# Delta rule: decay and key products of the prepared chunk made between the solution's steps

## The chip, the cores and the metric

The kernel runs on one core of a Trainium2 chip. The metric is the device time of one execution in microseconds (us); lower is better. The engines are TensorE (PE: matmuls; PEld: its weight loads), VectorE (DVE), ScalarE (ACT), GpSimd (POOL) and SyncE (SP), which issues the DMA transfers. Each runs its own list of instructions in order, and they wait for one another through semaphores.

## The reference

Four sublayers on 2 x 1024 tokens of 512 features, each as `x = x + f(layernorm(x))`: a gated delta rule (6 heads of 64), a feed-forward net with 4-bit weights, latent attention (16 heads), and a feed-forward net with 2:4 sparsity. The change lies in the first, whose core is this recurrence over the tokens:

```python
def step(S, inputs):
    q_t, k_t, v_t, g_t, b_t = inputs
    S = S * jnp.exp(g_t)[..., None, None]
    kv = jnp.einsum('bhk,bhkv->bhv', k_t, S)
    u = b_t[..., None] * (v_t - kv)
    S = S + jnp.einsum('bhk,bhv->bhkv', k_t, u)
    o_t = jnp.einsum('bhk,bhkv->bhv', q_t * scale, S)
    return (S, o_t)
```

q and k are divided by their norms. The outputs are normalised, gated and projected, and added to x.

## The kernel before

`project_front` makes q, k and v. `delta_rule` then goes through each sequence in 8 chunks (c = 0 to 7) of 128 tokens, both sequences and all six heads at once: 12 pairs of sequence and head, worked on in three groups of four (f = 0 to 2), each a bank of 128 x 512. Inside a chunk the recurrence is a triangular system. Its matrix is made from key products and decays; its four 32 x 32 diagonal blocks are inverted on GpSimd, and the rest of the solution comes in three steps.

Each of the four compute engines has its own order of work, written out by hand in a loop over c. In iteration c the chunk c is solved and its state carried on, the output of chunk c - 1 is finished, and the chunk `ahead` = c + 2 is prepared (for c up to 5). Names that matter here:

- `off_blocks(c)` (TensorE, L1168): products with the inverted diagonal blocks. It needs them back from DRAM (`dr_diag<-blocks_t`).
- `refine_solution(c, 0..2)`: TensorE multiplies (L1190), VectorE subtracts into z (L1600), one group at a time. Then `apply_blocks` (TensorE, L1199) and `copy_solution` (ScalarE, L1409).
- Of the chunk ahead: `sum_keys` (VectorE, L1546 to L1555), `norm_logs` (ScalarE), `norms` (VectorE, L1508 to L1565), `values_and_keys` (VectorE, L1574 and L1576, four instructions); `decays_between` (TensorE, L1126 and L1128), which writes banks that `values_and_keys` reads and so waits for it, `exponent_of_decays` (ScalarE, L1376), `decay_columns` (ScalarE, L1346); `key_products` (TensorE, L1141) and `key_blocks` (VectorE, L1590, 24 instructions), which multiplies products by decays. The third group of key products takes the banks of the first again and waits for its key blocks.
- Of the output of chunk c - 1: `turn_output` (TensorE, L1274), `split_output` (ScalarE), `low_output` (VectorE, L1700), `project_output(c - 1, b)` for the two sequences b (TensorE, L73 to L75), `add_output` (VectorE, L1707).
- Carrying on: `turn_carried` (TensorE, L1212), `copy_carried` (ScalarE, L1416), `carry_state` (TensorE, L1227), `corrected_values` (VectorE, L1609), `outputs`, `gate_output`, `add_to_state`, `decay_state`, `add_state`.
- SP fetches the finished key blocks of chunk c + 2 (L963), then stores the inverse of chunk c + 1 when GpSimd has it (L975), then gives GpSimd the blocks of c + 2 (L969) and brings the inverse of c + 1 to its place (L983).
- GpSimd (L1052 and L1057) inverts one chunk's blocks in 31 pairs of instructions, then waits for those of the next.

Of the kernel before, what the change touches and what calls it, by code (L numbers as in the profile page):

```python
# [449 lines left out]
CHUNKS = SEQ // CHUNK  # L450
# [368 lines left out]
def delta_rule(nc, stream, ident, mask, hidden, qkv, beta, decay, eye, w_out, token_norm, fp4, codes, scales,  # L819
# [11 lines left out]
    with Scope(nc, "dr", give_back=True) as s:  # L831
# [72 lines left out]
        def both_of_four(ap, f):  # L904

            return ap[:, :, 4 * f:4 * f + 4, :]
# [158 lines left out]
        def _(pe):  # L1065
# [106 lines left out]
            def refine_solution(c, step):  # L1172
                source = z if step else rhs[:, c % 3]
                if step == 0:
                    pe.wait_ge(kv_done, 4 * c + 4)
                for f in range(FOURS):
                    if step == 0:
                        if f == 0 and c:
                            pe.wait_ge(state_done, 6 * c)
                        pe.wait_ge(m_done, 9 * c + 3 * f + 3)  # L1180
                    if step == 1:
                        pe.wait_ge(z_done, 9 * c + (2, 3, 3)[f])
                        if f == 2 and c:
                            pe.wait_ge(o_lo_done, 2 * c - 1)
                    if step == 2:
                        pe.wait_ge(z_done, 9 * c + 4 + f)
                        if f == 0 and c:
                            pe.wait_ge(o_lo_done, 2 * c)
                    for j in range(4):
                        last = pe.matmul(banks[Z_BANKS[step][f]][:, j * P:(j + 1) * P], m_t[:, 4 * f + j, :],  # L1190
                                         source[:, :, 4 * f + j, :], start=True, stop=True)
                    last.then_inc(z_ps, 1)

            def apply_blocks(c):
                pe.wait_ge(diag_t_in, 16 * QUARTERS * (c + 1))
                for f in range(FOURS):
                    pe.wait_ge(z_done, 9 * c + 7 + f)
                    for j in range(4):
                        last = pe.matmul(banks[Y_BANKS[f]][:, j * P:(j + 1) * P], diag_t[:, 4 * f + j, :],  # L1199
                                         z[:, :, 4 * f + j, :], start=True, stop=True)  # L1200
                    last.then_inc(y_ps, 1)
# [101 lines left out]
            for c in range(CHUNKS):  # L1303
                ahead = c + 2 if c + 2 < CHUNKS else None
                if ahead:
                    turn_queries(ahead)
                off_blocks(c)
                if ahead:
                    turn_keys_values(ahead)
                refine_solution(c, 0)  # L1310
                if c:
                    turn_output(c - 1)
                refine_solution(c, 1)
                refine_solution(c, 2)
                apply_blocks(c)
                if c:
                    project_output(c - 1, 0)
                if ahead:
                    decays_between(ahead)
                    key_products(ahead)  # L1320
                turn_carried(c, ahead)
                if c:
                    project_output(c - 1, 1)
                carry_state(c, ahead)
                if ahead:
                    turn_decayed_queries(ahead, c)
                outputs(c)
                if c != LAST:
                    add_to_state(c, ahead)
# [5 lines left out]
        def _(act):  # L1335
# [29 lines left out]
            def norm_logs(c):  # L1365
                act.wait_ge(summed, 3 * c + 3)
                act.activation(norm[:], sums[:], ACT.Ln).then_inc(logs_done, 1)
                act.wait_ge(logs_done, c + 1)
                act.activation(norm[:], norm[:], ACT.Exp, scale=-0.5).then_inc(norm_done, 1)
# [36 lines left out]
            def copy_solution(c):  # L1406
                for f in range(FOURS):
                    act.wait_ge(y_ps, FOURS * c + f + 1)
                    act.copy(both_of_four(z, f), bank_of_both(Y_BANKS[f])).then_inc(y_done, 1)  # L1409
# [53 lines left out]
            for c in range(CHUNKS):  # L1463
                ahead = c + 2 if c + 2 < CHUNKS else None
                if ahead:
                    square_queries(ahead)
                copy_off_blocks(c, 0)
                copy_off_blocks(c, 1)
                if c:
                    output_logs(c - 1)  # L1470
                copy_off_blocks(c, 2)
                if ahead:
                    square_keys(ahead)
                if c:
                    split_output(c - 1)
                if ahead:
                    norm_logs(ahead)
                copy_solution(c)
                if ahead:
                    exponent_of_decays(ahead)  # L1480
                    if ahead + 1 < CHUNKS:
                        decay_columns(ahead + 1)
                copy_carried(c)
                if ahead:
                    copy_queries(ahead)
                if c != LAST:
                    square_outputs(c)
                    turn_blocks(c + 1)
# [8 lines left out]
        def _(dve):  # L1497
# [266 lines left out]
            for c in range(CHUNKS):  # L1764
                ahead = c + 2 if c + 2 < CHUNKS else None
                if ahead:
                    decay_queries(ahead)
                if c:
                    output_sums(c - 1)
                if ahead:  # L1770
                    sum_queries(ahead)
                if c:
                    normalise_output(c - 1)
                if ahead:
                    for b in range(BATCH):
                        decay_keys(ahead, b)
                refine_solution(c, 0)
                if c:
                    low_output(c - 1)
                refine_solution(c, 1)  # L1780
                if ahead:
                    sum_keys(ahead)
                refine_solution(c, 2)
                if ahead:
                    norms(ahead)
                    values_and_keys(ahead)
                if c == CHUNKS - 1:
                    first_codes(0, (0, 1, 2))
                if c:
                    add_output(c - 1, 0)  # L1790
                if c >= 2:
                    token_stats(c - 2)
                if c == CHUNKS - 2:
                    token_moments(dve, token_norm, EARLY, 2 * SUB, 0)
                if ahead:
                    key_blocks(ahead)
                if c:
                    add_output(c - 1, 1)
                corrected_values(c)
                if c != LAST:  # L1800
                    gate_output(c)
                    decay_state(c)
                    add_state(c)
# [1280 lines left out]
```

## Time and profile before

| | us |
|---|---|
| median of 3 runs (lowest, highest) | 2779.55 (2772.53, 2780.12) |
| profiled execution | 2775.25 |
| its span | 2773.5 |
| TensorE, VectorE, ScalarE, GpSimd busy | 2623.4, 1653.6, 883.1, 380.4 |

The span is what the trace covers, from the first instruction to the last. The page cuts it into 40 slices of 69 us; the delta rule fills some five and a half of them, from about 165 to 558 us. The page's shares are means over four sublayers with different limits, so they say little of this stage; in it, GpSimd is busy in the largest share of its time, and nowhere else in the kernel is it busy at length. In the stretches below, the granted clock is TensorE's, as a share of 2.4 GHz: 1.00 is all of it, and where the lower level of 1.2 GHz was granted for a part the mean is less.

### The profile page before, as it was taken

The numbers are of one execution on the slowest core, as the hardware profiler recorded it, in microseconds if no ns is written. First come the engines' busy times: TensorE is split into PE (matmuls) and PEld (weight loads), VectorE is DVE, ScalarE is ACT, GpSimd is POOL, SyncE is SP. The second block draws the span as 40 slices with busy tenths as digits, with TensorE's granted clock in tenths as the row PEclk, the third lists the DMA queues.
The fourth block names the chain that finished last, engine by engine and source line by source line (L and its number), as shares of the span: only waits on it lengthen the run. The fifth ranks groups of instructions, "written<-read, shape, count | busy, mean of one in ns | idle before, by whom it ended". The sixth has DMA issues, their size and how long they took to land. (4 is left out here: it accounts for less than half of the span.)

```text
span 2773.5 us, 34337 instructions
## 1 busy us (share of the span) xinstructions
PE 2623.4 (95%) x12650; PEld 1956.6 (71%) x12650; DVE 1653.6 (60%) x2474; ACT 883.1 (32%) x1342; POOL 380.4 (14%) x676
## 2 busy tenths in 40 slices
PE   8966988789999999999999989999999989999998
PEld 7845777778888888888888863333333678888886
DVE  6887787664444444544454377777776465655554
ACT  3343443231111111121112135666656322222221
POOL 0027787300000000000000022222210100000000
PEclk9988999899999999999999998999999999999999
DMA  2343232210000000000000024222220001000001
GB/s 92 102 137 76 56 80 53 50 46 23 24 23 23 23 23 23 23 23 23 23 23 23 1 54 73 71 73 70 73 81 32 31 16 47 30 31 15 15 16 46
DMA packets 104218, 122.32 MB, mean 44 GB/s; under 512 B 47454, under 2 KB 80478, under 8 KB 102438
## 3 DMA queue, kind: packets, MB, share of 16 engines
q1 hardware_dynamic: 104102, 120.79, 15.4%
q8 instruction: 71, 1.16, 0.2%
q14 instruction: 45, 0.37, 0.0%
HBM read 88.26 MB, written 24.64 MB: 41 GB/s over the span
## 5 line engine op out<-in xcount | busy, mean ns | idle before, releaser
L2282 DVE TENSOR_REDUCE att_top<-att_scores 128x1 f32<-128x1024 f32 x256 | 312.3, 1224 | 128.6 <-PE att_scores L2442 128.5
L296 DVE TENSOR_TENSOR fp_hidden<-fp_gelu,fp_up 128x512 f32<-128x512 f32 x128 | 88.1, 688 | 440.8 <-PE fp_up L75 377.8
L2155 ACT ACTIVATE att_probs<-att_scores 128x1024 f32<-128x1024 f32 x256 | 262.3, 1025 | 189.7 <-PE att_scores L2467 187.9
L2482 PE MATMUL att_out<-att_probs,att_padded 128*64 128x512 f32 x1024 | 269.0, 615 | 2.9 <-issue 2.8
L278 DVE TENSOR_TENSOR k_stream<-k_stream,fp_down 128x512 f32<-128x512 f32 x256 | 175.3, 685 | 84.0 <-PE fp_down L75 80.6
L356 ACT ACTIVATE fp_gelu<-fp_gate 128x512 f32<-128x512 f32 x128 | 76.3, 596 | 420.0 <-PE fp_gate L75 419.2
L73 PE MATMUL fp_gate<-fp_feat_hi,fp_w_hi 128*128 128x512 f32 x512 | 200.6, 392 | 3.8 <-DVE fp_feat_lo L266 3.8
L74 PE MATMUL fp_gate<-fp_feat_lo,fp_w_hi 128*128 128x512 f32 x512 | 200.1, 391 | 0.0
L75 PE MATMUL fp_gate<-fp_feat_hi,fp_w_lo 128*128 128x512 f32 x512 | 199.9, 391 | 0.0
L73 PE MATMUL fp_down<-fp_w_hi,fp_h_hi 128*128 128x512 f32 x512 | 199.3, 389 | 0.0
L75 PE MATMUL fp_up<-fp_feat_hi,fp_w_lo 128*128 128x512 f32 x512 | 199.2, 389 | 0.0
L74 PE MATMUL fp_up<-fp_feat_lo,fp_w_hi 128*128 128x512 f32 x512 | 199.2, 389 | 0.0
L73 PE MATMUL fp_up<-fp_feat_hi,fp_w_hi 128*128 128x512 f32 x512 | 199.2, 389 | 0.0
L74 PE MATMUL fp_down<-fp_w_lo,fp_h_hi 128*128 128x512 f32 x512 | 199.2, 389 | 0.0
L75 PE MATMUL fp_down<-fp_w_hi,fp_h_lo 128*128 128x512 f32 x512 | 199.2, 389 | 0.0
L2467 PEld LDWEIGHTS att_scores<-att_stacks 64*128 64x128 f32 x512 | 48.0, 184 | 187.0 <-issue 109.2
L2793 DVE TENSOR_TENSOR la_values<-la_values,sp_up 128x512 f32<-128x512 f32 x64 | 43.9, 688 | 213.6 <-PE sp_up L75 212.6
L133 POOL TENSOR_TENSOR k_rstd<-k_var,k_power 128x8 f32<-128x8 f32 (+1 forms) x7 | 10.2, 1461 | 1130.1 <-DVE k_var L126 1130.0
L341 ACT CAST fp_w_hi<-f_weight 128x1536 fp32r<-128x1536 f32 x32 | 47.3, 1480 | 289.9 <-DVE f_weight L172 279.6
L1057 POOL TENSOR_TENSOR f_blocks<-f_blocks,dr_base_tmp 48x31 f32<-48x31 f32 (+21 forms) x248 | 133.2, 537 | 19.4
L2467 PE MATMUL att_scores<-att_stacks 64*128 64x512 f32 x512 | 127.7, 497 | 2.3 <-DVE att_top L2282 1.6
L1052 POOL TENSOR_TENSOR dr_base_tmp<-f_blocks 48x31 f32<-48x31 f32 (+21 forms) x248 | 119.1, 480 | 66.4 <-DMA f_blocks<-blocks_l 47.3
(339 smaller groups left out, 5570.9 us busy)
## 6 DMA issues: line engine op xcount, KB each, us to landing
f_early<-codes SPq DMA_DIRECT2D x16, 768.0 KB
f_early<-scales SPq DMA_DIRECT2D x16, 768.0 KB
att_stacks<-rotated SPq DMA_DIRECT2D x96, 128.0 KB
la_values<-w_sparse SPq DMA_DIRECT2D x10, 1024.0 KB, 4.8
f_early<-qkv SPq DMA_DIRECT2D x14, 576.0 KB, 6.0
att_stacks<-rotated SPq DMA_DIRECT2D x96, 64.0 KB
k_stream<-hidden SPq DMA_DIRECT2D x16, 256.0 KB, 4.5
att_stacks<-att_rot_hi SPq DMA_DIRECT2D x64, 64.0 KB
```

Of the source, the lines that this page charges most:

```text
L73: pe.matmul(out, w_hi, x_hi, start=start, stop=False)
L74: pe.matmul(out, w_hi, x_lo, start=False, stop=False)
L75: return pe.matmul(out, w_lo, x_hi, start=False, stop=stop)
L278: dve.tensor_tensor(tile, tile, down_ps[j][:], ALU.add).then_inc(added, 1)
L296: dve.tensor_tensor(hidden[:, c, :], gelu[:, c, :], up_ps[c][:], ALU.mult).then_inc(product_done, 1)
L356: act.activation(gelu[:, c, :], gate_ps[c][:], ACT.Gelu_apprx_tanh).then_inc(gelu_done, 1)
L1052: pool.tensor_tensor(update, base_l[rows, j, j + 1:].unsqueeze(2).broadcast_to(shape), base_t[rows, j, 0:done].unsqueeze(1).broadcast_to(s ...
L1057: pool.tensor_tensor(target, target, update, ALU.subtract).then_inc(base_step, 1)
L2155: act.activation(probs[:, tile % PROBS, :], key_bank(tile)[:], ACT.Exp).then_inc(exp_done, 1)
L2282: dve.tensor_reduce(top[g % 2][:, STACK + t:STACK + t + 1], query_bank(tile)[:], AX.XY, ALU.max, negate=True).then_inc(max_done, 1)
L2467: last = pe.matmul(key_bank(tile)[:, half, :], k_stack[j][rows, t * P:(t + 1) * P], q_stack[j][rows, half * TB:(half + 1) * TB], start=Tru ...
L2482: last = pe.matmul(out[rows, :], padded[:, g % 2, t, :], probs[:, t, half * TB:(half + 1) * TB], start=t == 0, stop=t == T - 1)
```

## The change

Pieces of work change places inside the iterations 0 to 5, on three engines. On TensorE `decays_between(ahead)` moves ahead of the third step, and `key_products(ahead)` ahead of `apply_blocks` and `project_output(c - 1, 0)`. On ScalarE `exponent_of_decays(ahead)` moves ahead of `copy_solution`. On VectorE `sum_keys(ahead)` moves ahead of `low_output` and the second step, `norms` and `values_and_keys` ahead of the third, and `key_blocks` ahead of the additions to the stream. SP and GpSimd keep their orders.

```diff
@@ TensorE @@
                 refine_solution(c, 1)
-                refine_solution(c, 2)
-                apply_blocks(c)
-                if c:
-                    project_output(c - 1, 0)
                 if ahead:
                     decays_between(ahead)
+                refine_solution(c, 2)
+                if ahead:
                     key_products(ahead)
+                apply_blocks(c)
+                if c:
+                    project_output(c - 1, 0)
                 turn_carried(c, ahead)
@@ ScalarE @@
                     norm_logs(ahead)
+                    exponent_of_decays(ahead)
                 copy_solution(c)
-                if ahead:
-                    exponent_of_decays(ahead)
-                    if ahead + 1 < CHUNKS:
-                        decay_columns(ahead + 1)
+                if ahead and ahead + 1 < CHUNKS:
+                    decay_columns(ahead + 1)
@@ VectorE @@
                 refine_solution(c, 0)
+                if ahead:
+                    sum_keys(ahead)
                 if c:
                     low_output(c - 1)
                 refine_solution(c, 1)
                 if ahead:
-                    sum_keys(ahead)
+                    norms(ahead)
+                    values_and_keys(ahead)
                 refine_solution(c, 2)
                 if ahead:
-                    norms(ahead)
-                    values_and_keys(ahead)
+                    key_blocks(ahead)
...
-                if ahead:
-                    key_blocks(ahead)
                 if c:
                     add_output(c - 1, 1)
```

TensorE in iteration 1, from the first step on, before. `dr_z,dr_m_t` are steps 1 and 2, `dr_diag_t` is apply_blocks, L73 to L75 the output's projection, `dr_g_cols` and `dr_shut` the decays, `f_early` the key products, `k_ident,dr_z` turn_carried:

```order
L1190 MATMUL dr_bank<-dr_z,dr_m_t 128x128 x24
L1199 MATMUL dr_bank<-dr_z,dr_diag_t 128x128 x12
L73 MATMUL dr_bank<-dr_w_hi,dr_o_hi 128x512
L74 MATMUL dr_bank<-dr_w_lo,dr_o_hi 128x512
L75 MATMUL dr_bank<-dr_w_hi,dr_o_lo 128x512
...
L1126 MATMUL dr_bank<-dr_g_cols,l_mask 128x512
L1128 MATMUL dr_bank<-dr_shut,dr_before_r 128x512
...
L1141 MATMUL dr_bank<-f_early 128x256 x12
L1212 MATMUL dr_bank<-k_ident,dr_z 128x128 x6
```

The same place now:

```order
L1190 MATMUL dr_bank<-dr_z,dr_m_t 128x128 x12
L1126 MATMUL dr_bank<-dr_g_cols,l_mask 128x512
L1128 MATMUL dr_bank<-dr_shut,dr_before_r 128x512
...
L1190 MATMUL dr_bank<-dr_z,dr_m_t 128x128 x12
L1141 MATMUL dr_bank<-f_early 128x256 x12
L1199 MATMUL dr_bank<-dr_z,dr_diag_t 128x128 x12
L73 MATMUL dr_bank<-dr_w_hi,dr_o_hi 128x512
L74 MATMUL dr_bank<-dr_w_lo,dr_o_hi 128x512
L75 MATMUL dr_bank<-dr_w_hi,dr_o_lo 128x512
...
L1212 MATMUL dr_bank<-k_ident,dr_z 128x128 x6
```

The decays stand between the second and the third step, the key products between the third step and apply_blocks.

VectorE in iteration 1 from the first step on, before (`dr_z` a step's three subtractions, `dr_o_lo` low_output, `dr_sums` to `dr_k_weight` sum_keys, `dr_correction` the first of norms):

```order
L1600 TENSOR_TENSOR dr_z<-dr_rhs,dr_bank 128x2x256 x3
L1700 TENSOR_TENSOR dr_o_lo<-dr_bank,dr_o_hi 128x384 x2
L1600 TENSOR_TENSOR dr_z<-dr_rhs,dr_bank 128x2x256 x3
L1546 TENSOR_REDUCE dr_sums<-dr_square 128x12
L1549 TENSOR_SCALAR dr_sums<-dr_sums 128x24
...
L1555 TENSOR_TENSOR dr_k_weight<-dr_weight,dr_e_all 128x12
L1600 TENSOR_TENSOR dr_z<-dr_rhs,dr_bank 128x2x256 x3
L1508 TENSOR_TENSOR dr_correction<-dr_norm 128x24
```

The same place now, on to the key blocks (`f_weight`):

```order
L1600 TENSOR_TENSOR dr_z<-dr_rhs,dr_bank 128x2x256 x3
L1546 TENSOR_REDUCE dr_sums<-dr_square 128x12
...
L1555 TENSOR_TENSOR dr_k_weight<-dr_weight,dr_e_all 128x12
L1700 TENSOR_TENSOR dr_o_lo<-dr_bank,dr_o_hi 128x384 x2
L1600 TENSOR_TENSOR dr_z<-dr_rhs,dr_bank 128x2x256 x3
L1508 TENSOR_TENSOR dr_correction<-dr_norm 128x24
...
L1576 TENSOR_TENSOR dr_k_d<-dr_bank,dr_k_weight 128x384
L1600 TENSOR_TENSOR dr_z<-dr_rhs,dr_bank 128x2x256 x3
L1590 SCALAR_TENSOR_TENSOR f_weight<-dr_bank,dr_weight,dr_att 128x128 x2
```

sum_keys stands ahead of low_output, norms and values_and_keys ahead of the third step, and the key blocks right behind it.

## Rows read from the trace of the kernel before

**Rows 1.** Timeline, GpSimd: start, us, instruction, idle before and releaser.

```profile
263.67 0.23 POOL L1052 TENSOR_TENSOR dr_base_tmp<-f_blocks 48x31 f32<-48x31 f32 x1 [6.20 <-DMA f_blocks<-blocks_l]
...
304.64 0.24 POOL L1052 TENSOR_TENSOR dr_base_tmp<-f_blocks 48x31 f32<-48x31 f32 x1 [3.58 <-DMA f_blocks<-blocks_l]
...
470.02 0.24 POOL L1052 TENSOR_TENSOR dr_base_tmp<-f_blocks 48x31 f32<-48x31 f32 x1 [3.73 <-DMA f_blocks<-blocks_l]
...
507.43 0.25 POOL L1057 TENSOR_TENSOR f_blocks<-f_blocks,dr_base_tmp 48x31 f32<-48x31 f32 x1
```

**Rows 2.** Timeline, TensorE, off_blocks of chunks 2, 3, 4 and 7.

```profile
307.45 4.47 PE L1168 MATMUL dr_bank<-f_weight,dr_diag 128*128 128x128 f32 x24 [2.85 <-DMA dr_diag<-blocks_t]
...
348.22 2.94 PE L1168 MATMUL dr_bank<-f_weight,dr_diag 128*128 128x128 f32 x24 [0.79 <-DMA dr_diag<-blocks_t]
...
389.72 4.57 PE L1168 MATMUL dr_bank<-f_weight,dr_diag 128*128 128x128 f32 x24 [2.48 <-DMA dr_diag<-blocks_t]
...
514.07 5.49 PE L1168 MATMUL dr_bank<-f_weight,dr_diag 128*128 128x128 f32 x24 [10.27 <-DMA dr_diag<-blocks_t]
```

**Rows 3.** Timeline, SP's queue: the fetches of the key blocks of chunks 2, 4, 7.

```profile
256.93 1.86 SPq L963 DMA_DIRECT2D blocks_l<-f_weight  x4
...
338.93 1.87 SPq L963 DMA_DIRECT2D blocks_l<-f_weight  x4
...
462.11 1.88 SPq L963 DMA_DIRECT2D blocks_l<-f_weight  x4
```

**Rows 4.** Timeline, VectorE, iteration 2 and the start of 3.

```profile
315.82 1.87 DVE L1600 TENSOR_TENSOR dr_z<-dr_rhs,dr_bank 128x512 f32<-128x512 f32 x3
...
320.12 0.69 DVE L1600 TENSOR_TENSOR dr_z<-dr_rhs,dr_bank 128x512 f32<-128x512 f32 x1 [0.20 <-PE dr_bank L1190]
320.73 0.95 DVE L1546 TENSOR_REDUCE dr_sums<-dr_square 128x12 f32<-128x768 f32 x1
...
322.80 1.88 DVE L1600 TENSOR_TENSOR dr_z<-dr_rhs,dr_bank 128x512 f32<-128x512 f32 x3
324.59 0.33 DVE L1508 TENSOR_TENSOR dr_correction<-dr_norm 128x24 f32<-128x24 f32 x1
...
327.16 0.55 DVE L1576 TENSOR_TENSOR dr_k_d<-dr_bank,dr_k_weight 128x384 f32<-128x384 f32 x1
...
333.13 0.61 DVE L1590 SCALAR_TENSOR_TENSOR f_weight<-dr_bank,dr_weight,dr_att 128x128 f32<-128x128 f32 x2 [2.49 <-PE dr_bank L1141]
...
340.23 1.12 DVE L1609 TENSOR_TENSOR dr_x_m<-dr_z,dr_bank 128x384 f32<-128x384 f32 x2
...
355.83 1.27 DVE L1600 TENSOR_TENSOR dr_z<-dr_rhs,dr_bank 128x512 f32<-128x512 f32 x2
```

**Rows 5.** Timeline, TensorE, iteration 2; the last is step 0 of iteration 3.

```profile
323.63 2.92 PE L1199 MATMUL dr_bank<-dr_z,dr_diag_t 128*128 128x128 f32 x24 [0.86 <-DVE dr_z L1600]
...
328.49 1.02 PE L1126 MATMUL dr_bank<-dr_g_cols,l_mask 128*128 128x512 f32 x2
...
331.85 2.00 PE L1141 MATMUL dr_bank<-f_early 64*128 64x256 f32 x16
...
336.47 0.85 PE L1212 MATMUL dr_bank<-k_ident,dr_z 128*128 128x128 f32 x6
...
339.26 1.50 PE L1227 MATMUL dr_bank<-dr_state,dr_w_t 128*128 128x128 f32 x12
...
352.31 2.84 PE L1190 MATMUL dr_bank<-dr_rhs,dr_m_t 128*128 128x128 f32 x24
```

**Rows 6.** Timeline, ScalarE, iteration 2.

```profile
331.96 0.60 ACT L1376 ACTIVATE dr_att<-dr_bank 128x512 f32<-128x512 f32 x1 [0.49 <-PE dr_bank L1128]
332.45 3.60 ACT L1346 ACTIVATE dr_g_cols<-l_mask,da_decay 128x128 f32<-128x128 f32 x12
```

**Rows 7.** Stretches from one off_blocks to the next; granted clock third from the end.

```profile
265.09:307.45 42.36, 36.34 (x268) 31.52 (x268) 33.45 (x82) 18.93 (x46) 33.69 (x67) 1.00 0.33 77
307.45:348.22 40.77, 38.00 (x267) 33.16 (x267) 30.95 (x74) 17.98 (x43) 32.45 (x61) 0.96 0.30 73
```

More of the change, by code:

```diff
@@ L1313, in _ @@
                 refine_solution(c, 1)
+                if ahead:
+                    decays_between(ahead)
                 refine_solution(c, 2)
+                if ahead:
+                    key_products(ahead)
                 apply_blocks(c)
@@ L1317, in _ @@
                     project_output(c - 1, 0)
-                if ahead:
-                    decays_between(ahead)
-                    key_products(ahead)
                 turn_carried(c, ahead)
@@ L1777, in _ @@
                 refine_solution(c, 0)
+                if ahead:
+                    sum_keys(ahead)
                 if c:
@@ L1794, in _ @@
                     token_moments(dve, token_norm, EARLY, 2 * SUB, 0)
-                if ahead:
-                    key_blocks(ahead)
                 if c:
```

## The prediction

> **What bounds the kernel now.** The page gives a busy TensorE (95%), but the change touches one stage of some 390 us, the delta rule at 165 to 558 us, so I left the page's shares and read the timeline of that stage, engine by engine, from the engine that waits.
>
> First GpSimd [rows 1]. It inverts the blocks of one chunk after another. The row of each first step names what it waited for, the transfer of the next blocks, and the idle time in it is 3.6 to 3.7 us where the loop runs evenly. Chunk 3 starts at 304.64, chunk 7 at 470.02: 41.35 us per chunk over four chunks. The inversion of chunk 7 takes 507.68 - 470.02 = 37.66 us, the rest is the hand-over by transfers.
>
> Then TensorE [rows 2]. off_blocks(c) needs the inverse of chunk c, and its rows say that it waited 2.85, 0.79 and 2.48 us for that transfer in chunks 2, 3 and 4, and 10.27 us in chunk 7. So at every chunk TensorE arrives first and GpSimd sets the time, but by 0.8 to 2.9 us only. That is the whole slack of the instruction chain.
>
> Last the other input of GpSimd, the blocks of chunk c + 2, which SP fetches when key_blocks is done on VectorE [rows 3]. For chunk 2 that fetch was issued at 256.93 and the inversion began at 263.67, after an idle of 6.20 instead of 3.6: here the fetch was the late one, and it takes 6.74 from fetch to start. For chunk 4, 338.93 + 6.74 = 345.67 against a start at 345.43: no slack. For chunk 7, 462.11 + 6.74 = 468.85 against 470.02: a slack of 1.17. So two loops stand within a few us of each other: GpSimd at 41.35, and the fetches, which also come each (462.11 - 256.93) / 5 = 41.04 us.
>
> The profiled execution took 2775.25 us (span 2773.5 and 1.75 around it); the median of the runs is 2779.55, 4.30 above.
>
> **The change part by part.** SP and GpSimd keep their order. VectorE, ScalarE and TensorE issue the same instructions in another order in iterations 0 to 5; nothing is added. What changes is who stands in line behind whom. I follow iteration 2 from its first solution step to the next one's [rows 4, 5].
>
> *sum_keys between step 0 and step 1.* Its five small instructions take 322.80 - 320.73 = 2.07. Before, they ran while TensorE computed step 2. Now low_output and step 1 stand behind them on VectorE, and TensorE's step 1 waits for both. Step 0's start to step 1's end was 320.12 + 0.69 - 315.82 = 4.99; the wait of 0.20 in it goes; with 2.07 it is 6.86.
>
> *norms and values_and_keys before step 2, decays_between before step 2.* TensorE's step 2 now stands behind decays_between, which waits for values_and_keys, since it writes the banks that this reads. From step 1's end: norms and the first batch 327.16 + 0.55 - 324.59 = 3.12, less 0.09 that overlaps; 0.15 from VectorE's end to TensorE's start (step 2's first subtraction ends near 323.48, apply_blocks starts 323.63); decays 331.85 - 328.49 = 3.36; step 2 itself 2.84, as the same 24 records take; the last subtraction 0.73. Sum 10.11. Before, step 2's subtractions ended 322.80 + 1.88 - 320.81 = 3.87 after step 1. So the solution ends 8.3 us later than before.
>
> *key_products before apply_blocks, key_blocks right behind step 2.* The first products pass under the last subtraction, 0 to 0.4 later; I take 0.2. So key_blocks starts 6.86 + 10.11 + 0.2 = 17.2 after step 0, where it was 333.13 - 315.82 = 17.3. The edit that should bring the blocks earlier brings them at the same moment: what the wait of VectorE for products gave back, the longer chain took.
>
> *apply_blocks and project_output(c - 1, 0) behind key_products.* These were 328.49 - 323.63 = 4.86 of TensorE's time, before the products and beside VectorE's work. Now they stand between the products and turn_carried, project_output(c - 1, 1) and carry_state, which start at 336.47 and 339.26 [rows 5], and corrected_values waits for carry_state. key_blocks' start to corrected_values was 340.23 - 333.13 = 7.10; it becomes 11.9. VectorE's additions to the stream and key_blocks end before that and hide in it. ScalarE's 3.60 of decay columns [rows 6] now follow copy_solution and end just as carry_state could start: late next, but covered.
>
> *From corrected_values to the next step 0*: 355.83 - 340.23 = 15.60, unchanged.
>
> *The exponents ahead of copy_solution on ScalarE*: they take 0.60 each [rows 6] and the copies now come later than they: nothing.
>
> Cycle: 17.2 + 11.9 + 15.6 = 44.7 us, where the fetches came each 41.04 and GpSimd needs 41.35. So the chain of instructions becomes the bound. Over the five cycles from chunk 2's fetch to chunk 7's: 5 x (44.7 - 41.04) = 18.3 later, less the slack 1.17, and in iteration 0, which has no output of an earlier chunk, about 0.7 is won. That is 16.4 at the start of GpSimd's last inversion. Behind it nothing is moved: TensorE's wait of 10.27 in chunk 7 takes up whatever TensorE itself was late beyond that, so the end moves by GpSimd's delay.
>
> *The clock.* TensorE now waits about 0.73 + 3.03 + 0.15 = 3.9 us before decays_between in each of six iterations. In the rows of before, off_blocks took 4.47 and 4.57 behind waits of 2.85 and 2.48, and 2.94 behind 0.79 [rows 2]; the stretch with the 4.47 has a granted clock of 0.96, the one before it 1.00 [rows 7], so part of the matmuls ran at 1.2 GHz instead of 2.4. Now the work behind the wait is decays and step 2, on the chain. The price is between 0 and 1.63 for each of six; as some of the low stretch can fall into the wait itself and off_blocks is spared its own, I take 0.5, so 3. Together 19.4.
>
> The Trainium skill says the same of a kernel that alternates short bursts with waits ("TensorE: Matmul & The Clock Gate", section "HAM oscillation"): the clock falls again at each such wait, not once. By this rule the full price is paid each time, and this speaks against the change. The trace agrees where the wait was long, with 4.47 against 2.94.
>
> Forecast: 2775.25 + 19.4 = 2794.7 in the state of the profile, 2799.0 on the median. I say 2797.
>
> **The rivals.**
> *Still hidden.* The moved pieces overlap better than my sum, and the cycle stays under 41.35. For it: key_blocks starts no later than before, and TensorE has 0.8 to 2.9 slack. Against it: 4.86 of TensorE's work passes from beside VectorE to behind it, and nothing of VectorE's is moved out of the way. It decides at a cycle of 41.35. Then the only gain is chunk 2's fetch, at most 6.20 - 3.6 = 2.6: 2772.7 to 2775.3, 2777 to 2780 on the median: not slower.
> *Chain, but at full clock.* Cycle of 44.7 or somewhat less, 43.5 if the small waits inside vanish too: 5 x 2.46 - 1.9 = 10.4 to 16.4, so 2785.7 to 2791.7, 2790 to 2796 on the median.
> *Every wait pays the clock in full.* 16.4 + 6 x 1.63 = 26.2: 2801.4, 2806 on the median.
> *Faster by more than 0.3%.* It would need GpSimd's own cycle of 41.35 to shrink, but its 37.66 of work and its transfers are untouched. Nothing in the rows speaks for it but a scatter of 7.6 us between the three runs.
>
> **How the numbers follow.** Forecast (part of the clock paid) 0.40, full clock 0.27, price in full 0.18, hidden 0.12, faster 0.03. A difference within 0.3% (8.3 us) can't be told from none here. Slower takes the three chain cases but for their lowest tail: 0.83. Same 0.14, faster 0.03. Range: from 2784, which leaves out the hidden case and nothing of the chain cases, to 2808, a little above the full price.
>
> **What would show it.** GpSimd's waits for blocks_l grow from 3.6 to some 6.5 in chunks 3 to 7, and the fetches of SP come each 44 to 46 us. TensorE's wait for the inverse at off_blocks vanishes in chunks 3 to 6; a new one of 3 to 4.5 us appears before decays_between, released by VectorE's values_and_keys. key_blocks follows the third subtraction at once. corrected_values starts near 12 us behind key_blocks. Granted clock of the stage falls below 0.95. I am wrong if off_blocks still waits for the transfer in every chunk, or if the fetches keep 41 us.

## The result and the profile after

The changed kernel takes 2814.65 us (median of 6 runs, 2808.96 to 2817.81), the kernel before 2778.10 beside it. The ratio is 1.0131, with a 95% interval of 1.0116 to 1.0147: slower by 36.6 us. The forecast was 2797 (2784 to 2808), so the sign was right, the size was half, and the time lies above the range. The profiled execution took 2813.18 us with a span of 2811.4, where before had 2775.25 and 2773.5; the span grew by 37.9 us. TensorE was busy for 2641.2 us (before 2623.4) for the same 12650 matmuls.

First the engine that sets the stage. Timeline of the changed kernel, GpSimd's first step for chunks 2, 3 and 7 and its last instruction (start, us, instruction, idle before it and releaser):

```profile
267.74 0.23 POOL L1052 TENSOR_TENSOR dr_base_tmp<-f_blocks 48x31 f32<-48x31 f32 x1 [10.18 <-DMA f_blocks<-blocks_l]
...
318.66 0.24 POOL L1052 TENSOR_TENSOR dr_base_tmp<-f_blocks 48x31 f32<-48x31 f32 x1 [13.78 <-DMA f_blocks<-blocks_l]
...
510.68 0.24 POOL L1052 TENSOR_TENSOR dr_base_tmp<-f_blocks 48x31 f32<-48x31 f32 x1 [10.09 <-DMA f_blocks<-blocks_l]
...
548.37 0.25 POOL L1057 TENSOR_TENSOR f_blocks<-f_blocks,dr_base_tmp 48x31 f32<-48x31 f32 x1
```

These answer to [rows 1]. GpSimd waited 3.6 to 3.7 us where the loop ran evenly and now waits 10 to 14 us at every chunk from 2 on. Its last instruction ends 40.94 us later (548.62 against 507.68). Between there and the end of the span 3.0 us are regained; 0.99 of them is off_blocks of the last chunk, 4.50 long in place of 5.49.

The fetches that it waits for, SP's queue, chunks 2, 3, 5 and 7:

```profile
261.19 1.86 SPq L963 DMA_DIRECT2D blocks_l<-f_weight  x4
312.48 1.87 SPq L963 DMA_DIRECT2D blocks_l<-f_weight  x4
...
408.79 1.87 SPq L963 DMA_DIRECT2D blocks_l<-f_weight  x4
...
504.40 1.87 SPq L963 DMA_DIRECT2D blocks_l<-f_weight  x4
```

[Rows 3] had 256.93 and 462.11. The first fetch is 4.26 us late, the second already 16.4 (296.12 before), the last 42.3: (504.40 - 261.19) / 5 = 48.64 us per chunk, where I had forecast 44.7. TensorE, for its part, no longer waits for the inverse in chunks 1 to 6: off_blocks of chunks 0 to 2 and 7 (against [rows 2]):

```profile
227.71 5.49 PE L1168 MATMUL dr_bank<-f_weight,dr_diag 128*128 128x128 f32 x24 [22.49 <-DMA dr_diag<-blocks_t]
...
276.77 2.84 PE L1168 MATMUL dr_bank<-f_weight,dr_diag 128*128 128x128 f32 x24
...
325.63 2.84 PE L1168 MATMUL dr_bank<-f_weight,dr_diag 128*128 128x128 f32 x24
...
554.85 4.50 PE L1168 MATMUL dr_bank<-f_weight,dr_diag 128*128 128x128 f32 x24 [7.47 <-DMA dr_diag<-blocks_t]
```

So the chain of instructions has taken the place of GpSimd as the bound. Where in the chain do the 48 us lie? VectorE of iteration 3 and the start of iteration 4, the counterpart of [rows 4]:

```profile
383.26 1.87 DVE L1600 TENSOR_TENSOR dr_z<-dr_rhs,dr_bank 128x512 f32<-128x512 f32 x3
385.05 0.94 DVE L1546 TENSOR_REDUCE dr_sums<-dr_square 128x12 f32<-128x768 f32 x1
386.02 0.51 DVE L1549 TENSOR_SCALAR dr_sums<-dr_sums 128x24 f32<-128x24 f32 x1
...
387.44 1.01 DVE L1700 TENSOR_TENSOR dr_o_lo<-dr_bank,dr_o_hi 128x384 fp32r<-128x384 f32 x2
388.38 1.87 DVE L1600 TENSOR_TENSOR dr_z<-dr_rhs,dr_bank 128x512 f32<-128x512 f32 x3
...
392.40 0.56 DVE L1574 TENSOR_TENSOR dr_rhs<-dr_bank,dr_inv_norm 128x384 f32<-128x384 f32 x1
...
400.03 0.69 DVE L1600 TENSOR_TENSOR dr_z<-dr_rhs,dr_bank 128x512 f32<-128x512 f32 x1 [5.69 <-PE dr_bank L1190]
...
402.99 0.61 DVE L1590 SCALAR_TENSOR_TENSOR f_weight<-dr_bank,dr_weight,dr_att 128x128 f32<-128x128 f32 x2 [0.48 <-PE dr_bank L1141]
...
414.90 1.13 DVE L1609 TENSOR_TENSOR dr_x_m<-dr_z,dr_bank 128x384 f32<-128x384 f32 x2
...
431.57 1.87 DVE L1600 TENSOR_TENSOR dr_z<-dr_rhs,dr_bank 128x512 f32<-128x512 f32 x3
```

TensorE between the second and the third step, same iteration:

```profile
388.14 1.13 PE L1190 MATMUL dr_bank<-dr_z,dr_m_t 128*128 128x128 f32 x8 [0.15 <-DVE dr_o_lo L1700]
393.57 2.04 PE L1126 MATMUL dr_bank<-dr_g_cols,l_mask 128*128 128x512 f32 x2 [4.30 <-DVE dr_k_d L1576]
394.62 1.42 PE L1128 MATMUL dr_bank<-dr_shut,dr_before_r 128*128 128x512 f32 x1
395.84 1.91 PE L1126 MATMUL dr_bank<-dr_g_cols,l_mask 128*128 128x512 f32 x2
396.76 1.26 PE L1128 MATMUL dr_bank<-dr_shut,dr_before_r 128*128 128x512 f32 x1
397.85 1.02 PE L1126 MATMUL dr_bank<-dr_g_cols,l_mask 128*128 128x512 f32 x2
398.31 0.80 PE L1128 MATMUL dr_bank<-dr_shut,dr_before_r 128*128 128x512 f32 x1
398.94 2.84 PE L1190 MATMUL dr_bank<-dr_z,dr_m_t 128*128 128x128 f32 x24
```

And the granted clock of the wait, of the decays and of what follows (windows; the columns are the stretch, its us, busy time and count of PE, PEld, DVE, ACT, POOL, the clock, the DMA share and GB/s):

```profile
390.00:393.57 3.57, 0.00 (x1) 0.03 (x1) 3.40 (x10) 0.00 (x0) 3.18 (x6) 0.62 0.00 0
393.57:398.94 5.37, 5.37 (x9) 2.65 (x10) 0.78 (x2) 1.19 (x2) 4.66 (x10) 0.62 0.00 0
398.94:404.00 5.06, 4.77 (x41) 4.11 (x39) 3.08 (x7) 0.60 (x1) 4.28 (x11) 1.00 0.01 3
```

The wait stands where it was foretold, with 4.30 us for the 3.9 of the sum. Behind it the first four decay rows take up to twice their time (2.04 and 1.42 us; the last pair takes 1.02, as in [rows 5], and 0.80), since most of their matmuls ran at 1.2 GHz, not 2.4. The decays take 398.94 - 393.57 = 5.37 us in place of 3.36.

Laid out over the iterations 1 to 4, from one first step to the next:

| stretch | before | forecast | after |
|---|---|---|---|
| step 0 start to step 1 end | 5.0 | 6.86 | 7.0 |
| step 1 end to decays start | | 3.18 | 3.1 to 3.4 |
| decays | 3.36 | 3.36 + 0.5 | 6.06, 5.45, 5.37, 5.02 |
| step 2 to first key block | | 3.8 | 4.05 |
| step 0 start to first key block | 17.1 to 17.7 | 17.2 + 0.5 | 20.3, 19.9, 19.7, 19.5 |
| first key block to corrected_values | 7.1 | 11.9 | 11.9 |
| corrected_values to next step 0 | 15.6 to 18.4 | 15.6 | 16.3 to 16.7 |
| cycle | 40.0 to 43.2 | 44.7 + 0.5 | 48.9, 48.0, 48.3, 47.6 |

### The profile page after: what moved, and what is told of

Read it like the earlier page. It is cut to its first block and busy times, and to the rows that moved or that the text cites. A ratio compares the mean times of both kernels' runs of the same rounds, so it can differ in the third digit from the quotient of the medians.

```text
span 2811.4 us, 34337 instructions
## 1 busy us (share of the span) xinstructions
PE 2641.2 (94%) x12650; PEld 1966.9 (70%) x12650; DVE 1659.4 (59%) x2474; ACT 881.9 (31%) x1342; POOL 379.9 (14%) x676
## 5 line engine op out<-in xcount | busy, mean ns | idle before, releaser
L73 PE MATMUL fp_gate<-fp_feat_hi,fp_w_hi 128*128 128x512 f32 x512 | 200.3, 391 | 4.2 <-DVE fp_feat_lo L266 4.2
L75 PE MATMUL fp_gate<-fp_feat_hi,fp_w_lo 128*128 128x512 f32 x512 | 199.7, 390 | 0.0
L73 PE MATMUL fp_down<-fp_w_hi,fp_h_hi 128*128 128x512 f32 x512 | 199.3, 389 | 0.0
L75 PE MATMUL fp_up<-fp_feat_hi,fp_w_lo 128*128 128x512 f32 x512 | 199.2, 389 | 0.0
L75 PE MATMUL fp_down<-fp_w_hi,fp_h_lo 128*128 128x512 f32 x512 | 199.2, 389 | 0.0
L73 PE MATMUL fp_up<-fp_feat_hi,fp_w_hi 128*128 128x512 f32 x512 | 199.2, 389 | 0.0
L2467 PEld LDWEIGHTS att_scores<-att_stacks 64*128 64x128 f32 x512 | 47.9, 184 | 187.0 <-issue 110.0
L341 ACT CAST fp_w_hi<-f_weight 128x1536 fp32r<-128x1536 f32 x32 | 47.3, 1480 | 288.9 <-DVE f_weight L172 279.6
L1057 POOL TENSOR_TENSOR f_blocks<-f_blocks,dr_base_tmp 48x31 f32<-48x31 f32 (+21 forms) x248 | 133.0, 536 | 19.4
```

Source lines behind the costliest of these rows:

```text
L73: pe.matmul(out, w_hi, x_hi, start=start, stop=False)
L75: return pe.matmul(out, w_lo, x_hi, start=False, stop=stop)
L1057: pool.tensor_tensor(target, target, update, ALU.subtract).then_inc(base_step, 1)
L2467: last = pe.matmul(key_bank(tile)[:, half, :], k_stack[j][rows, t * P:(t + 1) * P], q_stack[j][rows, half * TB:(half + 1) * TB], start=Tru ...
```

## The experiments

Each was timed beside the kernel before, whose median was 2775.10 to 2777.08 us there and 2778.10 beside the changed kernel; so between two kernels that were not timed together, a difference is good to some 3 us. "Cycle" is the time from one iteration's first step to the next one's, in the middle of the loop.

**The wait filled.** Is the low clock the price, or only a sign of the wait? The changed kernel with matmuls of no use in the wait before the decays, into a bank that is free once low_output is done:

```diff
+            def keep_busy(c):
+                if c:
+                    pe.wait_ge(o_lo_done, 2 * c)
+                for _ in range(FILL):    # 14
+                    pe.matmul(banks[1][:], before_r[:], shut[:].rearrange("p h t -> p (h t)"), start=True, stop=True)
...
+                    keep_busy(c)
                     decays_between(ahead)
```

> The changed kernel, with 14 extra matmuls of 128x512 (of constants, into a bank that nobody reads before it is written again) on TensorE where it waits 4.30 us before decays_between. Output unchanged. In the changed kernel decays_between takes 5.37 us from its start to step 2 where it took 3.36 before the change. If the half clock behind the wait is the part of the loss that my sum lacked, the granted clock of the stage rises, decays take about 3.4 again, the cycle of the fetches falls from 48.3 to some 46 us and the kernel by 10 to 14 us, to about 2802. If the clock is a bystander, the time stays within 3 us of 2814, or rises by what the extra matmuls delay.

Measured: 2803.79 us, ratio 1.0100 (1.0084 to 1.0117). TensorE of this kernel, iteration 3; L1136 is the filler, L1127 and L1129 the decays, L1197 the third step:

```profile
380.58 3.44 PE L1136 MATMUL dr_bank<-dr_shut,dr_before_r 128*128 128x512 f32 x14
385.15 1.10 PE L1127 MATMUL dr_bank<-dr_g_cols,l_mask 128*128 128x512 f32 x2 [1.12 <-DVE dr_k_d L1584]
...
387.87 0.80 PE L1129 MATMUL dr_bank<-dr_shut,dr_before_r 128*128 128x512 f32 x1
388.50 2.84 PE L1197 MATMUL dr_bank<-dr_z,dr_m_t 128*128 128x128 f32 x24
```

The decays take 3.35 in every iteration, and the cycle is 46.2 instead of 48.2. Of the 36.6 us, 10.9 are gone by the two medians, 7.9 if each kernel is taken against the kernel before beside it. VectorE's part is as late as before, so this is the clock alone.

**The decays back behind the third step,** VectorE's and ScalarE's moves and the key products as in the change:

```diff
                 refine_solution(c, 1)
-                if ahead:
-                    decays_between(ahead)
                 refine_solution(c, 2)
                 if ahead:
+                    decays_between(ahead)
                     key_products(ahead)
```

> The changed kernel, with decays_between alone moved back behind step 2 on TensorE; VectorE and ScalarE as changed, key_products still ahead of apply_blocks and project_output. If the wait for values_and_keys ahead of step 2 on TensorE is what costs (first theory), the cycle falls to GpSimd's 41.35 and the time to 2775 to 2781. If the work put behind key_products costs as I summed it (apply and project, 4.86 of each cycle: the rival), the cycle stays at 44 or more and the time above 2793.

Measured: 2787.89 us, ratio 1.0043 (1.0029 to 1.0057), cycle 43.5. TensorE, iteration 3:

```profile
378.10 1.10 PE L1126 MATMUL dr_bank<-dr_g_cols,l_mask 128*128 128x512 f32 x2 [1.58 <-DVE dr_k_d L1575]
```

The third step now fills most of the wait: the decays start 1.6 us after it, take 3.4 us again, and the first key block comes 15.1 us after step 0. So 24 to 27 of the 36.6 us hang on where TensorE's decays stand. The rest goes with the key products: 11.9 from key blocks to corrected_values is unchanged. The time lies between what the two theories had (2775 to 2781, above 2793): both costs are there.

**Apply and project ahead of the key products:**

```diff
                 refine_solution(c, 2)
-                if ahead:
-                    key_products(ahead)
                 apply_blocks(c)
                 if c:
                     project_output(c - 1, 0)
+                if ahead:
+                    key_products(ahead)
```

> The changed kernel, with apply_blocks and project_output(c - 1, 0) again ahead of key_products on TensorE; decays_between stays ahead of step 2. By the rival (apply and project behind the products lengthen the way to carry_state) the cycle falls by up to 4.9 us and the time by up to 29, to 2785 to 2795. By the first theory the wait before decays stays, key_blocks starts 4.9 later and corrected_values no earlier, since VectorE's 24 key blocks then stand in its way: 2814 to 2824.

Measured: 2818.45 us, ratio 1.0161 (1.0144 to 1.0178), cycle 47.3 to 50.1. The key blocks come 24.0 to 25.5 after step 0 (19.5 to 20.3 in the change) and corrected_values mostly 8.6 after them (11.9). One stretch loses 4.7 us, the other gives 3.3 back: the 4.86 us of apply and project are on the chain on either side of the products, because the making of the decay differences, which they used to cover, is over by then.

**sum_keys back behind the second step** (change otherwise whole), and **sum_keys moved alone** (before otherwise):

```diff
                 refine_solution(c, 0)
-                if ahead:
-                    sum_keys(ahead)
                 if c:
                     low_output(c - 1)
                 refine_solution(c, 1)
                 if ahead:
+                    sum_keys(ahead)
                     norms(ahead)
```

> The changed kernel, with sum_keys moved behind step 1 on VectorE (ahead of norms). If sum_keys ahead of low_output and step 1 costs its own 2.07 to 2.39 us in each cycle, the time falls by 12, to 2802. If it only changes sides (step 1 ends 2 earlier, but norms starts no earlier, as it now has sum_keys and the logarithm on ScalarE ahead of it), the time stays at 2814, or rises by up to 4.

> The kernel before with sum_keys alone moved ahead of low_output and step 1 on VectorE. By my sum step 1 ends 2.07 later, but step 2 then has nothing of sum_keys ahead of it and is bound by TensorE; the chain grows by about 1 and stays under GpSimd's cycle: 0 to +4 us. If the piece costs its full 2.07 to 2.4 in each cycle and there is no slack: +10 to +14.

Measured: 2825.33 us, ratio 1.0182 (1.0164 to 1.0200) for the first, 2777.08 us, ratio 1.0001 (0.9992 to 1.0011) for the second. In the change, moving sum_keys early is a help of 11 to 14 us. Neither expectation (2802; 2814, or up to 4 more) had that: back in its old place it stands in the wait ahead of the decays, which grows to 6.19 us in iteration 3. Alone it costs the first two steps 1.5 to 2 us and the start of the key blocks up to 1.1, and nothing of it reaches the end.

**The two main parts, each alone on the kernel before.** First the decays, row norms and decay differences ahead of the third step; then the key products ahead of apply and project, the key blocks ahead of the additions to the stream, the exponents ahead of the copies:

```diff
                 refine_solution(c, 1)
+                if ahead:
+                    decays_between(ahead)
                 refine_solution(c, 2)
...
-                    decays_between(ahead)
```

```diff
                 refine_solution(c, 2)
-                apply_blocks(c)
-                if c:
-                    project_output(c - 1, 0)
                 if ahead:
                     decays_between(ahead)
                     key_products(ahead)
+                apply_blocks(c)
+                if c:
+                    project_output(c - 1, 0)
```

> The kernel before with one part of the change alone: TensorE's decay sums stand ahead of step 2, and VectorE's row norms and decay differences with them; key products, key blocks, the output's correction and the exponents stay where they were. Theory (a new wait of TensorE, its price in clock on top): decay sums at 5 to 6 us from their start to step 2 in place of 3.4, the stretch from step 2 to corrected_values longer by these 5 to 6 us, the rest of the iteration as before: an iteration of 44.6 us at full clock to 47.9, +20 to +45 us. Rival (only the two parts together lengthen the chain, since VectorE was early enough for one): under +10 us.

> The kernel before with the other part alone: the key products stand ahead of the blocks' application and the projection on TensorE, the key blocks ahead of the output's correction on VectorE, the exponents ahead of the copy of the solution on ScalarE; the decay sums stay behind step 2. Theory (parts add): what the chain gains or loses here is the difference between the changed kernel and the one with the decays alone; the 1.3 us of key products and the blocks' 3 us in front of the application, an iteration of 42.4 to 44.3 us against 41.2, +5 to +20 us. Rival (the corrected values come 4.9 us later by the projection behind them only, and the inversion had that much room): within 3 us of the kernel before.

Measured: 2825.96 us, ratio 1.0169 (1.0146 to 1.0191), and 2821.12 us, ratio 1.0155 (1.0136 to 1.0174). That is 48.9 and 44.0 us above the kernel before. I had 20 to 45 for the first and 5 to 20 for the second, so the first missed by a little and the second clearly. Both parts with sum_keys in its old place are the kernel of 2825.33 us above, 50.2 over its kernel before. So the second part adds next to nothing to the first, and it is the early sum_keys that lets the whole change cost less (36.6). TensorE of the second kernel, iteration 3, shows why:

```profile
385.31 5.62 PE L1190 MATMUL dr_bank<-dr_z,dr_m_t 128*128 128x128 f32 x48
395.95 2.05 PE L1126 MATMUL dr_bank<-dr_g_cols,l_mask 128*128 128x512 f32 x2 [5.01 <-DVE dr_k_d L1576]
397.00 1.42 PE L1128 MATMUL dr_bank<-dr_shut,dr_before_r 128*128 128x512 f32 x1
```

and of the first:

```profile
392.20 2.05 PE L1126 MATMUL dr_bank<-dr_g_cols,l_mask 128*128 128x512 f32 x2 [6.14 <-DVE dr_k_d L1577]
```

In the kernel before, apply and project (323.63 to 328.49) fill exactly the time in which VectorE makes the decay differences; the decays follow without a wait in [rows 5]. Either part takes that filling away. What is left is the same uncovered wait of 5 to 6 us with the same slow decays behind it, and the 4.86 us on the chain besides. The kernel with both parts pays it once.

**GpSimd's inversion cut** from 31 steps to 1 in the kernel before, in the changed one, and in the changed one with the filler. These kernels leave most of the inversion out, so their output is not the reference's; all transfers stay:

```diff
-                for j in range(BASE - 1):
+                for j in range(1):
```

> The kernel before with GpSimd's inversions cut to the first of 31 steps for each chunk (the solution is then not the right one; the instructions of the other engines are all there). It shows the cycle of the instruction chain by itself. If GpSimd sets the pace before the change and the chain has the 1 to 3 us of slack that I read, the fetches come each 38 to 40 us instead of 41.04. If the chain and not GpSimd already set it, they stay at 41.

> The changed kernel with the same cut. If after the change the chain of TensorE and VectorE sets the pace by itself, the fetches still come each 47 to 48.5 us, as they do with the inversions. If GpSimd and its hand-over are still part of the loop, they come clearly faster, below 46. Small VectorE instructions that take 0.17 to 0.55 beside GpSimd's should take 0.17 throughout, if GpSimd's work is what stretches them.

> The changed kernel with two edits at once: 14 matmuls of no use ahead of the decay sums (the wait for VectorE filled), and GpSimd's inversion cut from 31 steps to 1 (the inverse is then not the reference's). Alone the first gave 46.2 us per iteration and the second 44.8, against 48.2. Theory (clock and GpSimd's company are two separate prices that add): 42.5 us per iteration, about 2765 to 2775 us. Rival (they are one price, each removed by either): 44 us or more, 2780 or above.

Measured: 2744.98 us (two runs; ratio 0.9890, 0.9872 to 0.9908), 2782.46 (1.0027, 1.0016 to 1.0038) and 2772.42 (0.9983, 0.9974 to 0.9993). The cycles are 38.70, 44.2 to 45.4, and 42.51 in each iteration. This takes the chain apart. The chain of before needs 38.70 when GpSimd does next to nothing, less than the 41.35 of GpSimd. The changed kernel loses 3.4 us of its 48.2 though GpSimd no longer bounds it, so GpSimd costs something merely by running. And filler and cut together give 42.51, where 48.2 less 2.0 less 3.4 is 42.8: the two prices are separate and add.

By stretches, the 3.4 are 0.65 up to the end of step 1, 1.1 from there to the decays and 1.8 from corrected_values to the next step 0; the decays are as slow as in the changed kernel (5.0 to 6.2 in iterations 1 to 5). What is longer there is seen in VectorE's groups, 200 to 500 us, each shape apart (busy us, mean ns of one). The changed kernel:

```profile
L1590 DVE SCALAR_TENSOR_TENSOR f_weight<-dr_bank,dr_weight,dr_att 128x128 f32<-128x128 f32 x70 | 21.1, 344 | 2.9 <-PE dr_bank L1141 2.9
...
L1658 DVE TENSOR_TENSOR dr_o_n<-dr_o_n,dr_o_norm 128x384 f32<-128x384 f32 x10 | 9.2, 954 | 0.2
...
L1549 DVE TENSOR_SCALAR dr_sums<-dr_sums 128x24 f32<-128x24 f32 x6 | 3.0, 500 | 0.2
L1510 DVE SCALAR_TENSOR_TENSOR dr_correction<-dr_correction,dr_sums 128x24 f32<-128x24 f32 x6 | 3.0, 492 | 0.2
```

The same with the inversion cut:

```profile
L1590 DVE SCALAR_TENSOR_TENSOR f_weight<-dr_bank,dr_weight,dr_att 128x128 f32<-128x128 f32 x75 | 22.6, 343 | 2.9 <-PE dr_bank L1141 2.9
...
L1658 DVE TENSOR_TENSOR dr_o_n<-dr_o_n,dr_o_norm 128x384 f32<-128x384 f32 x12 | 6.2, 555 | 0.2
...
L1510 DVE SCALAR_TENSOR_TENSOR dr_correction<-dr_correction,dr_sums 128x24 f32<-128x24 f32 x6 | 1.1, 183 | 0.2
...
L1549 DVE TENSOR_SCALAR dr_sums<-dr_sums 128x24 f32<-128x24 f32 x6 | 1.1, 178 | 0.2
```

Some small instructions take 0.5 us instead of 0.18; the key blocks, which read a bank of products, take 0.34 in both. In the kernel before, with its inversion, L1549, L1510 and L1658 took 310, 183 and 852 ns, so it paid less for GpSimd's company than the changed kernel did.

**Was there slack?** The kernel before with the blocks of chunk c + 2 given to GpSimd ahead of the store of the inverse of c + 1 on SP (the fetch stands ahead of both in any case), and the kernel before with the whole change in iteration 3 alone:

```diff
-                take_inverse(given, base_t, base_done, blocks_t, t_out, diag_in)
                 if taken is not None:
                     place_blocks(taken)
+                take_inverse(given, base_t, base_done, blocks_t, t_out, diag_in)
```

> The kernel before, with one change on SP: the blocks of chunk c + 2 go to GpSimd's buffer ahead of the wait for the inverse of chunk c + 1, not behind it (the buffer has two halves). GpSimd's idle time of 3.6 to 4.8 us between chunks should shrink. If GpSimd's cycle of 41.35 is the bound and the chain by itself needs 39 to 40, the stage gains 1 to 2 us in each of five or six cycles: 2768 to 2773 against 2778. If the chain has no slack, nothing: within 2 us.

> The kernel before with the whole change in iteration 3 alone, the other iterations as they were. Theory (no slack anywhere: every iteration's chain sets the next): iteration 3 becomes longer by 6 to 7.5 us and the end of the span by as much, 2781 to 2784 us. Rival (the 1 to 3 us of slack that my prediction took off): +4 to +5 us. Second rival (GpSimd's idle time between inversions takes it up): under +3 us.

Measured: 2779.33 us, ratio 1.0011 (1.0002 to 1.0020), and 2784.55 us, ratio 1.0025 (1.0015 to 1.0036). The first, SP's fetch and GpSimd of chunk 5:

```profile
384.03 1.87 SPq L963 DMA_DIRECT2D blocks_l<-f_weight  x4
...
390.19 0.23 POOL L1052 TENSOR_TENSOR dr_base_tmp<-f_blocks 48x31 f32<-48x31 f32 x1 [3.49 <-DMA f_blocks<-blocks_l]
```

and TensorE:

```profile
394.18 2.95 PE L1168 MATMUL dr_bank<-f_weight,dr_diag 128*128 128x128 f32 x24 [1.67 <-DMA dr_diag<-blocks_t]
```

GpSimd's idle time stays at 3.5, and it now starts 6.2 us after the fetch in each of the chunks 4 to 7, where it was 6.5 to 9.0 before. So what it waits for is the fetch, and with it the key blocks, while TensorE waits 1.67 us for the inverse. The two wait for each other: the loop runs from the inversion of a chunk through its off_blocks and the key blocks of the chunk two further on to their fetch, and back to GpSimd. So handing over earlier gives nothing: 41.08 us per chunk from 3 to 7 for 41.35, and no shorter time. It may also be why the kernel before had so little slack though its chain by itself needs only 38.70; that is argued and not tested. The second, GpSimd of chunks 5 and 6:

```profile
389.42 0.24 POOL L1053 TENSOR_TENSOR dr_base_tmp<-f_blocks 48x31 f32<-48x31 f32 x1 [4.97 <-DMA f_blocks<-blocks_l]
437.30 0.23 POOL L1053 TENSOR_TENSOR dr_base_tmp<-f_blocks 48x31 f32<-48x31 f32 x1 [10.34 <-DMA f_blocks<-blocks_l]
```

This iteration takes 47.9 us and the inversions after it are late by 8.5 us where 1.7 was there before it (387.71 and 428.79 before): 6.8 for one changed iteration, 7.5 on the medians (2784.55 against 2777.08). That is the cycle of the changed kernel less that of GpSimd, 48.2 - 41.35 = 6.9. The price is paid per iteration, and beyond GpSimd's own cycle the loop absorbs none of it. The expectation had 6 to 7.5 us.

No order tried beats the one before. What an order can win lies in the chain, and GpSimd's 41.35 us hide the chain there; the 1.1% of the cut inversion shows where time is to be had.

## Why the size was wrong

The mechanism held in the main, and three terms of the sum did not.

1. *The bound changes from GpSimd to the chain.* Right: off_blocks waits for the inverse in no chunk between 1 and 6, GpSimd waits for its blocks in all. The signs that I had named for it were too small: waits of 6.5 us and fetches each 44 to 46, where 10 to 14 and 48.6 came.
2. *sum_keys ahead of the second step, 6.86.* 7.0. Right.
3. *A new wait of 3.9 before the decays, released by the decay differences.* 4.30 in iteration 3, 26.0 us in six. Right.
4. *Key blocks to corrected_values 11.9.* 11.91, to the digit; its part of the loss, 4.8 per cycle, is the largest.
5. *The clock, bounds 0 to 1.63 per iteration, 0.5 taken.* This step failed. The decays took 6.18, 6.06, 5.45, 5.37, 5.02 and 5.02 in the six iterations for 3.36 (3.44 in iteration 0): 1.7 to 2.7 each, 12.9 in all, where I put 3 and my rival of the full price had 9.8. The upper bound came from off_blocks with 4.57 behind a wait of 2.48. It wasn't one: [rows 2] also hold 5.49 behind 10.27, 2.55 above 2.94, and the new wait of 4.3 us is longer than those that the bound was read from. Nor does the length of a wait give the price by itself: off_blocks took 2.95 behind 2.89 in the kernel with sum_keys moved alone, and 5.49 behind 3.28 in the one with the change in iteration 3. Taking 0.5 because some of the low stretch could fall into the wait was a guess; the windows show 0.62 in the wait and 0.62 over the decays. The Trainium skill ("TensorE: Matmul & The Clock Gate", section "HAM oscillation") has the price paid at each such wait and not once, and all six iterations agree. I had quoted the rule and then weighed it at 0.18.
6. *From corrected_values to the next first step 15.60, unchanged.* Failed: 16.3 to 16.7. I took the shortest of the four in iterations 1 to 4, one without a long wait of TensorE in it. With the inversion cut the same stretch is 14.63 in either kernel. So the remainder comes with GpSimd's work beside VectorE; why it is larger in the changed kernel is not shown. This is 0.85 per cycle, 3.4 in four.
7. *Iteration 0.* The first fetch is 4.26 later. 1.60 of it is older than the change (off_blocks of chunk 0 started at 227.71 for 226.85 and took 5.49 for 4.47, and step 0 followed 1.60 later). The other 2.66 is the clock in the decays (2.74), so of the 0.7 to be won 0.1 came. What also failed stands behind it. I had the decay columns end "just as carry_state could start: late next, but covered". They are covered only where project_output is there, and iteration 0 has none. TensorE there, and ScalarE:

```profile
262.28 0.87 PE L1212 MATMUL dr_bank<-k_ident,dr_z 128*128 128x128 f32 x6 [0.68 <-ACT dr_z L1410]
266.15 2.93 PE L1227 MATMUL dr_bank<-dr_state,dr_w_t 128*128 128x128 f32 x12 [3.00 <-ACT dr_w_t L1417]
```

```profile
262.12 3.61 ACT L1347 ACTIVATE dr_g_cols<-l_mask,da_decay 128x128 f32<-128x128 f32 x12
265.64 0.83 ACT L1417 COPY dr_w_t<-dr_bank 128x384 f32<-128x384 f32 x2
```

   carry_state waits 3.00 (0.24 before) for the copy that stands behind the decay columns, and then takes 2.93 where it took 1.60: 4.1 more. My 11.9 for this iteration had room for part of it, since it held a projection that iteration 0 lacks; the stretches measured 12.52 for the 11.9 and 18.46 for the 15.60.
8. *Slack 1.17 at the last chunk.* The fetch is 42.29 later and GpSimd's start 40.66, so it was 1.63. Near enough.

The sum with what was measured: first fetch 4.3; from it to the second 12.1 (51.29 for 39.19); four more cycles of 47.98 for 41.50, 25.9; less 1.6: 40.7 at GpSimd's last inversion, where I had 16.4 to 19.4. Of the 21.3 that the 19.4 lacks, 9.9 is clock in the decays (12.9 less the 3). 6.3 lies between corrected_values and the next step 0: 2.9 behind iteration 0 and 3.4 in the four after it. 2.7 is the way from step 0 to the key blocks in iterations 1 to 5, some 0.5 above 17.2 each with the clock taken off. 1.6 is the late start, 0.6 the gain that did not come, and 0.7 the way from key blocks to corrected_values, nearly all in iteration 0; the larger slack takes 0.5 back. The other way round, from the cut kernels: without GpSimd the change costs 42.51 - 38.70 = 3.81 per cycle (4.82 for apply and project, less 1.02 won at the key blocks), and the clock and GpSimd's company together 48.21 - 42.51 = 5.70 on top. Of those 9.5, 41.35 - 38.70 = 2.65 were in the cycle of the kernel before already, as GpSimd's work and its company, and 6.9 is left.

The range failed by the same terms as the centre: its upper end took the clock's worst case from one row, and held nothing for the stretch to the next step 0 or for iteration 0.

## What to carry to other kernels

Before work is moved past a wait, ask what fills the wait now. Here apply and project covered the time in which VectorE made the operands of the decays, and every order that left this time unfilled cost 1.3 to 1.8%. A new wait of TensorE of 4 us that comes again in every iteration is priced with the slow clock in full on what stands behind it, from the largest such price that the trace shows (2.55 in [rows 2]; 1.7 to 2.7 measured). And the iteration that lacks a part (the first, the last) is worked out by itself, since that part may be the cover.

## What the runs showed of the hardware

*GpSimd stretches VectorE.* Beside GpSimd's inversion some of VectorE's small instructions took 0.5 us instead of 0.18, in the changed kernel L1549 500 ns for 178, L1510 492 for 183, L1658 954 for 555. L1590 and L1574, which read a bank of products, kept their 0.34 and 0.55. The Trainium skill ("SBUF — State Buffer", section "SBUF: two separate sides") says that VectorE and GpSimd share a pair of ports that one instruction holds exclusively: for VectorE, an operation in a two-port performance mode, or one with two inputs in SBUF against a GpSimd operation that reads SBUF. The trace agrees in kind: L1658 and L1510 have both inputs in SBUF, L1590 and L1574 one in a bank, and L1546, a sum over one input in SBUF, keeps its 0.94. L1549 is stretched too and has one input; it would have to be of the first kind, and no run here shows its mode. On the chain this came to 3.4 us per iteration of the changed kernel. That the ports are the cause is the page's account; the runs show only that the stretching ends with the inversion.

*The clock was low already in the wait and stayed low behind it.* In iteration 3 TensorE's last matmul ended at 389.27 and the decays started at 393.57. The granted clock was 1.00 up to 390, 0.94 in the next us, 0.50 from 391 to 397, 0.65 in the next us and 1.00 from 398 on; that makes 0.62 over the wait and 0.62 over the 5.4 us of decays. Matmuls of no use in the wait kept the decays at 3.35.
